# Product-key memory: six of eight heads computed densely in place of four, in chunks of 4 by 32 keys, with the map of each head prepared in the bank of the gathered sums

### What is the reference?

```python
h = tok(x)                          # depthwise conv, norm over the sequence, PReLU
h = h + attn0(layernorm(h))         # linear attention with a masked weight
h = h + pk_memory_attn(layernorm(h))
h = h + l1_attn(layernorm(h))       # linear attention, 8 heads
h = h + moe(layernorm(h))           # 8 experts, the best 2

def _pk(x):                         # per token and head, 2 sides of 64 sub-keys
    sim = einsum('pbnhd,pkhd->pbnhk', q, pk_keys)
    scores, idx = top_k(sim, 16)                    # per side
    index = idx[0][..., :, None] + 64 * idx[1][..., None, :]
    score = scores[0][..., :, None] + scores[1][..., None, :]
    final, pos = top_k(score.reshape(..., 256), 16)
    return softmax(final), take_along_axis(index, pos)

k = einsum('bnhk,bnhkd->bnhd', w, keys_table[ind])      # 16 of 4096 rows per head
v = einsum('bnhk,bnhkd->bnhd', w, values_table[ind])
out = causal_softmax_attention(q, k, v) @ Wo
```

### Which lines change?

Six heads are dense and two gathered, so a pair has 192 beats and 64 gathers. A chunk now holds 4 keys of one side by 32 of the other in place of 2 by 64; the rank code and the scores use selectors of their own, and the scores come as f16 pieces (a high and a low part) that VectorE writes during the selection, in four layouts. A beat's two score matmuls have 256 columns each. The heads' maps are transposed into `p_g`, the bank of the gathered sums, in three fills, and ScalarE alone copies them; `mov` becomes a ring of two. The lags between exponential, mask and product, the ring of `ew` and the numbers of most steps change. The table's rows are laid out on the host in the order of the new chunks.

```diff
-DENSE = 4
+DENSE = 6
-EW_RING = 16
+EW_RING = 8
-MASK_AT = 3
-LAG = 9
+MASK_AT = 2
+LAG = 6
+MOV_RING = 2
...
-FRONT_AT = PREP_BEATS * (DENSE - 1) + 1
-TOKENS_END = FRONT_AT + 0.25 * BEATS
+FRONT_AT = 2
+TOKENS_END = FRONT_AT + 0.27 * BEATS
-SELECT_END = BEATS - 1.5
+PREP_AT = 10
+SELECT_END = CHUNKS * (DENSE - 1) + PREP_AT - 8
+def at_prep(d, beat):
+    return CHUNKS * ((d - 1) % DENSE) + PREP_AT + beat
+FILLS = ((2, 4), (4, 5), (0, 2))
+FILL_AT = (0, 2, 6)
+def at_sum(j, part):
+    return CHUNKS * ((j + 1) * DENSE // GATHERED - 1) + 22 + part
+WEIGH = min(0.95 * BEATS / (2 * GATHERED), (at_sum(0, 0) - 4) / 2) / (3 - RING // 2)
+def at_weigh(m, part):
+    return at_sum(m // 2, 0) - 2 - WEIGH * (2 - m % 2 - part / 4)
...
# VectorE, in the selection, per sequence and side
+                for d in range(DENSE):
+                    V.tensor_scalar(below[:, d, :], sim[:, u, GATHERED + d, :], tops[:, GATHERED + d, 0:1], FLOOR,
+                                    ALU.subtract, ALU.max)
...
+                    V.tensor_copy(high, halves)
...
+                    last = V.tensor_tensor(low, halves, high, ALU.subtract)
...
# VectorE, prepare
-            dve.wait_ge(ranks_kept, DENSE * pair.n + d + 1)
-            V.tensor_scalar(mov[d][:, 1, :], p_f[:, 256:512], FLOOR, None, ALU.max)
-            V.scalar_tensor_tensor(mov[d][:, 2, :], p_f[:, 256:512], FLOOR, mov[d][:, 1, :], ALU.max, ALU.subtract
-                                   ).then_inc(mov_ready, 1)
# ScalarE, prepare
-            A.copy(mov[d][:, 0, :], p_f[:, 0:256]).then_inc(ranks_kept, 1)
+            for part, (first, last) in enumerate(FILLS):
+                yield at_prep(d, FILL_AT[part] + 1)
+                act.wait_ge(map_tr, 3 * DENSE * pair.n + 3 * d + part + 1)
+                A.copy(mov[mov_slot(d)][:, first:last, :].rearrange("q a t -> q (a t)"),
+                       p_g[:, 0:2 * T * (last - first)]).then_inc(bank_free, 1)
# TensorE, prepare
+            for part, (first, last) in enumerate(FILLS):
...
+                        hold(pe, bank_free, use)
...
+                for a in range(max(first, 1), last):
+                    for p in range(2):
+                        at = 2 * T * (a - first) + T * p
+                        last_mm = M(p_g[:, at:at + T], pieces[pair.par][:, p, d, a - 1, :], ident_h[:, :],
+                                    start=True, stop=True)
# TensorE, a beat
-            M(bank[:, :], sel, mov[d][:, 0:2, :].rearrange("q a t -> q (a t)"), start=True, stop=False,
-              skip_group_check=True)
-            M(bank[:, 2 * T:4 * T], sel, mov[d][:, 2, :], start=False, stop=True, skip_group_check=True
+            M(bank[:, 0:2 * T], rank_sel[:, c % CHUNKS, :], mov[mov_slot(d)][:, 0, :], start=True, stop=True)
+            M(bank[:, 2 * T:4 * T], piece_sel[:, k, :], mov[mov_slot(d)][:, 1 + layout, :], start=True, stop=True
               ).then_inc(pair_mm, 1)
```

More of the change, by code:

```diff
@@ L40 @@
 BEATS = DENSE * CHUNKS
+HALF = SUBKEYS // 2
+LAYOUTS = 4
+PER_LAYOUT = CHUNKS // LAYOUTS
 QUAD = 4
@@ L77, in spread @@
     return {name: first + (last - first) * k / max(len(names) - 1, 1) for k, name in enumerate(names)}
-PREP_BEATS = 8
 TAIL_END = LAG + 3
-FRONT_AT = PREP_BEATS * (DENSE - 1) + 1
-TOKENS_END = FRONT_AT + 0.25 * BEATS
+FRONT_AT = 2
+TOKENS_END = FRONT_AT + 0.27 * BEATS
 FRONT = spread(FRONT_AT, TOKENS_END,
@@ L88 @@
                "root3 xh2 xh2_tr xh2_copy")
-SELECT_END = BEATS - 1.5
+PREP_AT = 10
+SELECT_END = CHUNKS * (DENSE - 1) + PREP_AT - 8
 def at_select(us):
-    return TOKENS_END + 1 + (SELECT_END - TOKENS_END - 1) * us / 71.0
+    return TOKENS_END + 5 + (SELECT_END - TOKENS_END - 5) * us / 66.0
 def at_unit(u, us):
     return at_select(6.6 * u + us)
[L101 to L105, removed]
+def at_prep(d, beat):
+    return CHUNKS * ((d - 1) % DENSE) + PREP_AT + beat
+FILLS = ((2, 4), (4, 5), (0, 2))
+FILL_AT = (0, 2, 6)
 EARLY = {"queries": 1, "q_copy": 2}
@@ L112, with mov_slot, at_gather, bank_use @@
               "xn_tr xn_copy logit gap gap_e mix hid y out store")
-SUM_STEP = (BEATS - 10) / GATHERED
+def at_sum(j, part):
+    return CHUNKS * ((j + 1) * DENSE // GATHERED - 1) + 22 + part
+WEIGH = min(0.95 * BEATS / (2 * GATHERED), (at_sum(0, 0) - 4) / 2) / (3 - RING // 2)
+def mov_slot(d):
+    return 2 if DENSE % 2 and d == DENSE - 1 else d % 2
 def at_weigh(m, part):
-    return 1 + SUM_STEP / 2 * (m + part / 4)
-def at_sum(j, part):
-    return 2 + SUM_STEP * (j + 1) + part
+    return at_sum(m // 2, 0) - 2 - WEIGH * (2 - m % 2 - part / 4)
+def at_gather(m, k):
+    return at_weigh(m, 0) - WEIGH * (1 - k / TOPK) - 6
 def after_dense(d):
     ready = CHUNKS * (d + 1) + LAG + 1
-    j = sum(at_sum(j, 0) <= ready for j in range(GATHERED))
-    return ready, max(ready + 1, at_sum(j - 1, 5) + 1 if j else 0) if d < DENSE - 1 else ready + 1
+    return ready, ready + 1
 BANK_ORDER = [k for _, k in sorted([(at_sum(j, 0), ("sum", j)) for j in range(GATHERED)]
-                                   + [(after_dense(d)[1], ("dense", d)) for d in range(DENSE)])]
-def bank_use(kind, k):
-    return BANK_ORDER.index((kind, k))
+                                   + [(after_dense(d)[1], ("dense", d)) for d in range(DENSE)]
+                                   + [(at_prep(d, FILL_AT[i] - 2 * (i == 2)), ("map", 3 * d + i))
+                                      for d in range(DENSE) for i in range(3)])]
+def bank_use(pair, kind, k):
+    at = BANK_ORDER.index((kind, k))
+    if kind == "map" and k < 3:
+        return k if isinstance(pair.n, int) and pair.n == 0 else 3 + len(BANK_ORDER) * (pair.n - 1) + at
+    last = isinstance(pair.n, int) and pair.n == PAIRS - 1
+    return 3 + len(BANK_ORDER) * pair.n + at - 3 * (last and at > BANK_ORDER.index(("map", 2)))
 def interleave(*chains):
@@ L211, in build @@
     eps_ln = sb("eps_ln", [T, 1])
-    pair_sel = sb("pair_sel", [128, CHUNKS, 128], F16)
+    rank_sel = sb("rank_sel", [128, CHUNKS, 128], F16)
+    piece_sel = sb("piece_sel", [128, PER_LAYOUT, 128], F16)
     conv_sb = sb("conv_sb", [128, 3, C])
@@ L256, in build @@
     top_i = sb("top_i", [T, SIDES, 2 * HEADS, TOPK], U32)
-    top_h = sb("top_h", [T, SIDES, 2 * HEADS, TOPK], F16)
+    scratch = sim[:, :, :, :].rearrange("t u h k -> t (u h k)").bitcast(F16)
+    top_h = scratch[:, 0:4 * HEADS * TOPK].rearrange("t (s g k) -> t s g k", s=SIDES, k=TOPK)
     cand = sb("cand", [T, 2 * HEADS, CANDP])
@@ L267, in build @@
     pos_h = sb("pos_h", [T, PICKS, 2], F16)
-    onehot = sb("onehot", [T, PICKS, CANDP], F16)
+    _at = 4 * HEADS * TOPK
+    onehot = scratch[:, _at:_at + PICKS * CANDP].rearrange("t (k c) -> t k c", c=CANDP)
     half_hot = onehot[:, :, 0:CANDP // 2]
@@ L271, in build @@
     idx = [sb(f"idx{p}", [T, 2, PICKS], I32) for p in range(2)]
-    below = sb("below", [T, 2, DENSE, SIDES, SUBKEYS])
-    chosen = sb("chosen", [T, 2, DENSE, CANDP], F16)
+    below = sb("below", [T, DENSE, SUBKEYS])
+    pieces = [sb(f"pieces{p}", [T, 2, DENSE, LAYOUTS, 128], F16) for p in range(2)]
+    _at += PICKS * CANDP
+    chosen = scratch[:, _at:_at + 2 * DENSE * CANDP].rearrange("t (p d c) -> t p d c", p=2, c=CANDP)
     rank_n = sb("rank_n", [T, 2 * DENSE, TOPK], F16)
@@ L279, in build @@
     rank_hot = [sb(f"rank_hot{p}", [T, TOPK, SIDES, SUBKEYS], F16) for p in range(2)]
-    mov = [sb(f"mov{d}", [128, 3, 2 * T], F16) for d in range(DENSE)]
+    mov = [sb(f"mov{d}", [128, 1 + LAYOUTS, 2 * T], F16) for d in range(MOV_RING)]
     tab = sb("tab", [128, TAB_RING, QUAD, KV])
@@ L384, in build @@
     bank_free = sem("bank_free")
+    pieces_ready = sem("pieces_ready")
     ranks_ready = sem("ranks_ready")
-    ranks_tr = sem("ranks_tr")
-    ranks_kept = sem("ranks_kept")
-    mov_ready = sem("mov_ready")
+    map_tr = sem("map_tr")
     tab_loaded = [sem(f"tab_loaded{k}") for k in range(TAB_RING)]
@@ L438, in build @@
     N_CONST_DMAS = 14
-    BUILT = 9
+    BUILT = 10
     POOL_CONSTS = 16
@@ L496, in _ @@
         G.memset(eps_tok[:, :], EPS_TOK).then_inc(pool_ones, 1)
-        G.memset(pair_sel[:, :, :].rearrange("k c m -> k (c m)"), 1.0).then_inc(pool_ones, 1)
+        G.memset(rank_sel[:, :, :].rearrange("k c m -> k (c m)"), 1.0).then_inc(pool_ones, 1)
+        G.memset(piece_sel[:, :, :].rearrange("k c m -> k (c m)"), 1.0).then_inc(pool_ones, 1)
         pool.wait_ge(pool_ones, BUILT)
@@ L530, in _ @@
         pool.wait_ge(pool_ones, BUILT + 1)
[L531 to L538, removed]
+        for h1 in range(2):
+            for h0 in range(2):
+                first = PER_LAYOUT * (2 * h1 + h0)
+                side0 = rank_sel[0:SUBKEYS, first:first + PER_LAYOUT, :].rearrange("k c (l i) -> k (c l) i", i=HALF)
+                G.affine_select(out=side0, in_=side0, pattern=[[0, HALF], [-1, HALF]], compare_op=ALU.is_equal,
+                                fill=0.0, base=-HALF * h0, channel_multiplier=1).then_inc(pool_ones, 1)
+        pool.wait_ge(pool_ones, BUILT + 5)
+        for h1 in range(2):
```

(106 more changed lines are left out.)

### Where does the old version spend its time?

The page is one execution under the profiler, slowest core; times in us unless marked ns, Lnnn a source line. Parts: engine busy times, 40 slices in busy tenths (PEclk is TensorE's granted clock), DMA queues, the critical chain, the costliest instruction groups (busy, mean ns, idle before and its releaser), DMA issues.

```text
span 21550.7 us, 277117 instructions
## 1 busy us (share of the span) xinstructions
PE 12895.5 (60%) x67936; PEld 9025.2 (42%) x67936; DVE 10167.7 (47%) x43072; ACT 8701.3 (40%) x23491; POOL 8205.9 (38%) x8223
## 2 busy tenths in 40 slices
PE   4656565555656565656556566656565665656556
PEld 3444444444444444444444444434444444434444
DVE  4445454454444444545445444444454544545443
ACT  2433444334444343444433444434344443434434
POOL 3343333343433334343343333333433334333332
PEclk7777777777777777777777777777777777777777
DMA  1111111111111111111111111111111111111111
GB/s 50 51 51 52 51 52 51 51 52 51 53 52 52 52 51 53 51 52 52 51 52 52 52 52 51 53 52 52 52 50 52 52 52 51 52 51 51 52 51 44
DMA packets 595741, 1109.74 MB, mean 51 GB/s; under 512 B 183248, under 2 KB 200144, under 8 KB 594000
## 3 DMA queue, kind: packets, MB, share of 16 engines
q0 software_dynamic: 262144, 537.40, 8.7%
q1 hardware_dynamic: 314192, 547.90, 8.1%
q10 hardware_dynamic: 17696, 4.46, 0.1%
HBM read 1084.90 MB, written 4.19 MB: 51 GB/s over the span
## 4 chain that ended last, share of the span: by engine, by line
PE 40%; issue 24%; another core or an unknown queue 16%; DVE 10%; ACT 9%; DVEq 2%; ACTq 0%; POOL 0%; POOLq 0%
PE p_d L1276 10%; PE p_g L1320 8%; PE p_s L1263 6%; ACT ew L1025 4%; PE p_s L1265 3%; PE p_f L1246 3%; ACT gath L1067 2%; PE p_x L1429 2%; DVE ew L812 2%; ACT prob L1112 1%; PE p_x L1369 1%; PE p_x L1422 1%; PE p_f L1232 1%; DVE top_i L665 1%
## 5 line engine op out<-in xcount | busy, mean ns | idle before, releaser
L554 POOL DMA_INDIRECT gath<-in_table,idx x8192 | 8189.0, 1000 | 13179.6 <-PE p_g L1320 6691.3
L1025 ACT ACTIVATE ew<-p_s 128x512 f32<-128x512 f32 x8192 | 4793.0, 606 | 10408.5 <-remote 5742.2
L1276 PE MATMUL p_d<-ew,tab 128*128 128x256 f32 x16384 | 5504.0, 420 | 2314.0 <-ACT dense_t_sb L1030 1527.5
L812 DVE SCALAR_TENSOR_TENSOR ew<-ew 128x256 f32<-128x256 f32 x8192 | 3336.3, 423 | 6885.7 <-issue 3952.2
L1263 PE MATMUL p_s<-mov,pair_sel 128*128 128x512 f16 x8192 | 3423.2, 418 | 2917.7 <-issue 2310.3
L1276 PEld LDWEIGHTS p_d<-ew,tab 128*128 128x128 f32 x16384 | 2783.4, 212 | 3629.0 <-issue 2866.8
L1067 ACT ACTIVATE gath<-gath,kv_w 128x128 f32<-128x128 f32 x8192 | 2871.4, 410 | 0.0
L1265 PE MATMUL p_s<-mov,pair_sel 128*128 128x256 f16 x8192 | 2417.0, 295 | 63.0 <-issue 61.4
L1263 PEld LDWEIGHTS p_s<-mov,pair_sel 128*128 128x128 f16 x8192 | 875.3, 107 | 3727.1 <-issue 3531.5
L1320 PE MATMUL p_g<-gath,ident 128*128 128x256 f32 x8192 | 2063.8, 397 | 6.0 <-issue 5.6
L1320 PEld LDWEIGHTS p_g<-gath,ident 128*128 128x128 f32 x8192 | 1618.2, 200 | 296.1 <-issue 59.1
(11 more groups left out here) (230 smaller groups left out, 13387.1 us busy)
## 6 DMA issues: line engine op xcount, KB each, us to landing
tab<-in_dense_t SPq DMA_DIRECT2D x2048, 256.0 KB
gath<-in_table,idx POOLq DMA_INDIRECT x8192
xin<-in_x SPq DMA_DIRECT2D x64, 128.0 KB
out<-h_out ACTq DMA_DIRECT2D x64, 64.0 KB
row_consts<-in_rows SPq DMA_DIRECT2D x1, 548.0 KB, 4.3
w_sb<-in_w SPq DMA_DIRECT2D x1, 512.0 KB, 5.8
w_sb<-in_w ACTq DMA_DIRECT2D x1, 256.0 KB, 4.7
gath<-in_wqpk_t SPq DMA_DIRECT2D x1, 256.0 KB, 5.5
```

Of the source, the lines that this page charges most:

```text
L554: G.indirect_dma_start(out=gath[:, slot, k, :], out_offset=None, in_=table[:, :], in_offset=bass.IndirectOffsetOnAxis(ap=idx[pair.par][:, ...
L812: V.scalar_tensor_tensor(ew[:, c % EW_RING, 2 * T:4 * T], ew[:, c % EW_RING, 0:2 * T], CHOSEN, ew[:, c % EW_RING, 2 * T:4 * T], ALU.is_gt, ...
L1025: A.activation(ew[:, c % EW_RING, :], p_s[c % PS_RING][:, :], ACT.Exp).then_inc(dense_e_ready, 1)
L1276: last = M(p_d[:, 0:2 * T], tab[:, u % TAB_RING, i, :], ew[:, c % EW_RING, 2 * T:4 * T], start=(k == 0), stop=(k == CHUNKS - 1))
```

### What were the times without the change?

| what | before |
|---|---|
| median of 3 | 21,527.94 us |
| TensorE matmul busy | 12,895.5 us (60%) |
| VectorE busy | 10,167.7 us (47%) |
| ScalarE busy | 8,701.3 us (40%) |
| GpSimd busy | 8,205.9 us (38%) |
| mean granted clock of TensorE | 0.758 |
| gathers (L554) | 8192, mean 1000 ns |
| exponentials (L1025) | 8192, mean 606 ns |
| one-hots of the dense heads (L790, L795) | 512 and 512, mean 1220 ns each |
| bytes moved by DMA | 1,109.74 MB, mean 51 GB/s |

### What did the forecast say?

It took the kernel as bound in turns, by waits for gathered rows (135 us a pair) and by work (200 us). Without the waits, 200 plus 17 to 38 plus some 10 gave about 242 us, 15,500 in all, range 14,300 to 17,200.

### Did it help?

Run time went down by 8.3%.

The changed kernel takes 19,762.41 us (median of 8 runs, 19,747.80 to 19,788.25) against 21,547.62 us before (median of 8, 21,520.24 to 21,599.82). The ratio is 0.917, with an interval of 0.9158 to 0.9181. The predicted time was 15,500 us and the upper end of its range 17,200.

The account below looks back on a forecast made before the run.

Parts of the forecast that it names:

- The step that failed: In the waits for gathered rows: with gathers halved to 64 a pair, needing at most 90 us, all 135 us would go.
- four idle stretches a pair: In the kernel before: four waits a period for gathered rows, TensorE nearly idle, adding up to an estimated 135 us.
- The price of the work: Per pair of the changed kernel: 200 us of work, plus 17 to 38, plus some 10 for new waits, about 242 us.
- The added work of 17 to 38 us: Per pair: TensorE's net gain of 17 us, or up to 38 with VectorE, near 198 us, as the fullest engine.
- some 10 for new waits: Per pair: shorter lags and the shared bank would bring new waits of some 10 us.
- the work before the change: In the kernel before: 336 us a pair less 135 us of waits leaves about 200 us for 128 beats.
- 128 beats at 0.12 us: On TensorE: score matmuls shrink to 256 columns each, a beat from 0.76 to about 0.64 us; old beats give back 14.
- 27 gathers in 38 us: On GpSimd: gathers are issued under 1.4 us apart, so 64 a pair need at most 90 us.
- the fullest engine: VectorE, 161 us busy in 340 before, would reach near 198 us a pair, with TensorE close behind.
- The slower side: Tighter order keeps TensorE stalling, its clock near the low level: 390 us a pair, 25,000 us; chance of slower 0.03.

### Why was the prediction wrong?

**The main cause of the outcome.** A long run of gathers (indirect DMAs) on GpSimd holds up the issue of VectorE, ScalarE and TensorE, and the changed kernel still issues its gathers in runs of 32. With the same gathers spaced one by one, that kernel took 15,917 us in place of 19,762. Over a run without gathers after the first pair, the kernel before lost 7,952 us to the 8,064 gathers of the other 63 pairs, and the changed kernel 19,762 - 15,792 = 3,970 us to its 4,032: 0.99 and 0.98 us a gather. The equal price before and after speaks for one cause. Halving the gathers thus gave back 3,982 us, of which the larger dense part took 15,792 - 13,596 = 2,196 us. The balance, 1,786 us, is the measured gain; it comes out so by the way that the differences are taken, and proves nothing by itself.

**The step that failed** is the one that let the whole idle time go. The prediction read four idle stretches a pair, an estimated 135 us, as waits for gathered rows; since the indices and ring slots would now be free long before ScalarE weighs the rows, it expected all of it to vanish. The reading was wrong. With the same gathers issued and nobody waiting for a row or reading one, the changed kernel took 19,792.58 us, the same as with them. In two stretches a pair TensorE still stood idle, in one of them 2.5 us busy in 20 while GpSimd issued 16 gathers. The stretches go with the gathers' issue, so they halved: 3,970 / 63 = 63 us a pair stayed, against 7,952 / 63 = 126 before. The idle time was thus sized well (135 us estimated) and given the wrong cause. For the kernel before, the run in which nobody waits was not made; that waits for rows had no part in its stretches rests on the equal price of a gather and on the lines below.

**What had told of it in the profile before.** The chain gave those stretches to another core or an unknown queue, which names no releaser. The "issue" share beside it, 15.4% of the period, was passed over: it is idle time in which an engine waited for nothing that the profile shows. The share alone tells little, since the changed kernel without gathers still has 12.1%; how the idle time is spaced tells more. In the timeline of the kernel before, inside the first stretch, VectorE's instructions on one line, with no wait on another engine between them, start 1.40 us apart (start us, us, and in brackets the idle time before):

```profile
8034.01 0.09 DVE L653 MATCH_VALUE_LOAD top_i<-top,sim 128x8 f32 x1 [1.87 <-issue]
8035.41 0.23 DVE L653 FIND_INDEX8 top_i<-top,sim 128x8 uint32<-128x64 f32 x1 [1.31 <-issue]
8036.82 0.09 DVE L653 MATCH_VALUE_LOAD top_i<-top,sim 128x8 f32 x1 [1.18 <-issue]
```

An engine that waits for rows doesn't creep through unrelated instructions; that is the sign that tells the two apart.

**What was right.** The price of the work was near: 242 us a pair had been summed from the rows, with nothing left for gathers, and the changed kernel without them took 247 (15,792 / 64). The added work of 17 to 38 us, with some 10 for new waits, measured 34 (2,196 / 64). In part the sum came near by luck: the work before the change, taken as 200 us, was 212 (13,596 / 64), and the 42 us added to it were 34, so two errors of opposite sign met. Two of its smaller readings are a little off, without effect: 128 beats at 0.12 us give back 15 us and not 14, and 27 gathers in 38 us are 1.41 us apart and not under 1.4. VectorE was called the fullest engine, but without gathers TensorE's matmuls covered 201 of 240 us and VectorE 185. Shorter lags and the shared bank did no visible harm, though neither was tried by itself: with the same gathers spread to one every 2.4 to 3 beats the whole kernel took 15,917 us, 0.7377 of the time before, and the unnamed share of its chain was 0%. That is near the 15,500 us that the change alone had been expected to bring.

**The slower side**, TensorE's clock falling for good, did not come: the mean granted clock rose from 0.758 to 0.847 of the higher level, 2.4 GHz. It still falls inside a run of gathers (0.51, near the lower level of 1.2 GHz), after TensorE had stood all but idle there, and recovers behind it: it was 0.95 in the 70 us behind the second run.

**What stays open** is what the gathers and the engines' issue share. A line of independent copies and matmuls and a loop over the same ones crept alike beside 96 gathers, one instruction per 1.4 us and engine. The Trainium skill, page "Runtime: NRT & Kernel Launch", section "Instruction fetch mechanics", says that an engine streams its instructions in 16 KiB blocks through a DMA queue of its own. The trace agrees as to the queues: 22 packets ran on two instruction queues while the line ran alone, between 10 and 130 us. But the loop alone ran at full pace for 125 us without any such packet, so a shortage of blocks would have spared it. The Trainium skill, page "SBUF — State Buffer", section "Who interferes with whom", holds that "only the shared port pair causes contention", between VectorE and GpSimd. That rule is about ports, and it does not explain this: ScalarE, which the rule leaves out, issued 34 copies in 50 us beside the gathers, where it issued 60 in 10 us alone, while each copy took 242 ns there and 240 alone. Nor does the gathers' traffic explain it: with the same gathers spaced out the DMA moved 71 GB/s against 57 and TensorE was busy 203 of 240 us, and in the line the creeping went on for some 12 us after the gathers' last packet. Every time here comes from an execution that the profiler recorded, so whether the recording has a part in the hold-up is not shown.

### What carries over to other kernels?

Before time around an indirect gather is booked as waiting for its data, look at what the engines do meanwhile: if unrelated instructions creep at a fixed step, it is the run of gathers itself that costs. Then the spacing is worth more than the count: halving the gathers took away half of what they cost (3,982 of 7,952 us) and had to be paid for with dense work, while spacing the rest out with a wait on a beat counter took away nearly all of the other half (3,845 of 3,970 us, 19.5% of the kernel's time). Spacing was not tried in the kernel before. Without gathers that one takes 13,596 us, 2,196 less than the changed one, so it might have gained more from spacing than from the change; its 128 gathers would have to stand about 1.7 us apart (212 / 128), closer than the 3 to 4 us at which single gathers were tried. A profile's unnamed share is a question, not a term of a sum; a run without the transfer settles it before the sum is made.

### What did the runs show of the hardware that had not been expected?

- Beside a long run of gathers, each 128 rows of 512 bytes and about 1.25 us after the one before, VectorE, ScalarE and TensorE each issue about one instruction per 1.4 us (34 to 36 in 50 us), in straight code and in a loop, though they don't touch the gathered data.
- It doesn't start or end at once. In the changed kernel a run began at 8026.7 us, ScalarE's first gap of over 5 us opens at 8034.2, TensorE's first long gap at 8036.5, and VectorE's even steps of 1.4 us begin at about 8042. Beside the line of copies the creeping outlasted the last gather's issue by 15 us (391.4 to 406.7).
- The price of a gather depends on its neighbours: 0.98 us in runs of 32 (3,970 / 4,032), 0.17 us in groups of four (674 / 4,032), 0.03 us one at a time (125 / 4,032), all in the same kernel. The last is rough: eight runs of the changed kernel spread over 40 us, and the kernel without gathers and the one with groups of four were run once each.
